# FP4 feed-forward and Mamba block: the rounding's floor divided between GpSimd and VectorE, and partial results of the scan kept in PSUM

### What is the reference?

```python
def fp4_quant_dequant(x):  # blocks of 16
    scale = jnp.maximum(jnp.max(jnp.abs(xb), axis=-1, keepdims=True) / 6.0, 1e-12)
    xn = xb / scale
    idx = jnp.searchsorted(_MID, jnp.abs(xn)) # grid 0, .5, 1, 1.5, 2, 3, 4, 6
    return (_GRID[idx] * jnp.sign(xn) * scale).reshape(shape)

def _L0_ffn_ref(x, w_gate, w_up, w_down):     # 256 -> 704 -> 256
    h = silu(fp4_linear(x, w_gate)) * fp4_linear(x, w_up)
    return fp4_linear(h, w_down)

x = x + 0.5 * _L0_ffn_ref(_layernorm(x), w_gate, w_up, w_down)
x = x + _L0_attn_ref(_layernorm(x), ...)      # x + mamba2(ln(x)), then + mlp(ln(x)), 256 -> 1024 -> 256
x = x + 0.5 * _L0_ffn_ref(_layernorm(x), w_gate, w_up, w_down)
```

### Which lines change?

There are five parts. First, for weights 0 to 3, x of tiles 0 to 3, h of tile 0 and all of tiles 8 to 11, GpSimd makes the floor for its own subtraction, and VectorE takes the maximum inside its sum, in one instruction. For the others VectorE still makes it ahead of both. Second, in step k = 1 GpSimd rounds h of tile 0 ahead of x of tile 3, and in step 2 TensorE and ScalarE take h ahead of x. Third, two operations on the decay's exponent go from VectorE to GpSimd, and a product of 16 columns with one factor per row is written as a product of two tensors. Fourth, in the scan the first and the last sum of y and the mask are written to PSUM, and the state's product has a bank of its own. Fifth, the turned input of the GELU net stays in PSUM, in another bank.

```diff
+        y_part, hu = banks[0], banks[1][0:NS, :]
+        g_mask = sc[:, 2 * P:3 * P]
...
-        d_tr, d_fc, d_pj = (banks[0:2], banks[3:5]), ((banks[0], banks[5]), (banks[3], banks[5])), (banks[1], banks[4])
+        d_tr, d_fc, d_pj = ((banks[6], banks[5]), banks[3:5]), ((banks[6], banks[5]), (banks[3], banks[5])), (banks[1], banks[4])
...
-        def at_least_one_step(dve, magic):
-            return dve.tensor_scalar(magic, magic, 1.5 * MAGIC, None, ALU.max)
+        def at_least_one_step(eng, out, magic):
+            return eng.tensor_scalar(out, magic, 1.5 * MAGIC, None, ALU.max)
+
+        def add_step(dve, out, magic, y):
+            return dve.scalar_tensor_tensor(out, magic, 1.5 * MAGIC, y, ALU.max, ALU.add)
+
+        EARLY_X, EARLY_H, POOL_W = 4, 1, 4
+
+        def with_pool(i, early):
+            return i < early or i >= TILES
...
         def codes_dve(dve, j):
-            ch.done(at_least_one_step(dve, w_magic[j % 3][:, :]))
-            dve.tensor_tensor(w[j][:, :], w_magic[j % 3][:, :], y_w, ALU.add).then_inc(w_codes_ready, 1)
+            if j >= POOL_W:
+                at_least_one_step(dve, w_magic[j % 3][:, :], w_magic[j % 3][:, :]).then_inc(w_step_dve, 1)
+                dve.wait_ge(w_step_dve, j + 1 - POOL_W)
+            add_step(dve, w[j][:, :], w_magic[j % 3][:, :], y_w).then_inc(w_codes_ready, 1)
...
         def codes_pool(pool, j):
-            pool.wait_ge(w_codes_ready, j + 1)
             if j >= 2:
                 pool.wait_ge(w_turned_ready, 2 * (j - 1))
-            pool.tensor_tensor(wq[j % 2][:, :], w_magic[j % 3][:, :], w[j][:, :], ALU.subtract)\
+            magic = w_magic[j % 3]
+            if j < POOL_W:
+                magic = wq[j % 2]
+                pool.wait_ge(w_abs_ready, j + 1)
+                at_least_one_step(pool, wq[j % 2][:, :], w_magic[j % 3][:, :]).then_inc(w_step_ready, 1)
+                pool.wait_ge(w_step_ready, j + 1)
+            pool.wait_ge(w_codes_ready, j + 1)
+            pool.tensor_tensor(wq[j % 2][:, :], magic[:, :], w[j][:, :], ALU.subtract)\
                 .then_inc(w_code_ready, 1)
...
+                if with_pool(i, EARLY_H):
+                    magic = hq
+                    pool.wait_ge(habs_ready, i + 1)
+                    at_least_one_step(pool, hq[:, odd, cols], h_magic[:, odd, cols]).then_inc(h_step_pool, 1)
...
+            if k == 1:
+                take_h()
...
+                if with_pool(i, EARLY_X):
+                    magic = xq
+                    pool.wait_ge(xabs_ready, i + 1)
+                    at_least_one_step(pool, xq[:, par], x_magic[:, par]).then_inc(x_step_pool, 1)
...
-                    ins = dve.tensor_scalar(largest[:, NBH:NBH + NBX], largest[:, NBH:NBH + NBX], f_rstd[:, par, :], None,
-                                            ALU.mult)
+                    ins = dve.tensor_tensor(largest[:, NBH:NBH + NBX], largest[:, NBH:NBH + NBX],
+                                            f_rstd[:, par, :].to_broadcast([P, NBX]), ALU.mult)
...
-            if not starting:
+            if k == 2:
+                turn_h()
+                turn_x()
+            elif not starting:
                 turn_x()
                 turn_h()
...
-        def exponent_dve(dve):
+        def exponent_pool(pool):
...
         def front_pe(pe, ch):
+            pe.wait_ge(mix_ready, ch * 2)
...
         def chunk_pe(pe, ch):
-                pe.wait_ge(yx_used, ch + 1)
-                pe.matmul(yx[0:NS, :], bt[:, 0:NS], dtx_end[:, :, :].rearrange("p h e -> p (h e)"), start=True, stop=True)\
+                pe.matmul(hu, bt[:, 0:NS], dtx_end[:, :, :].rearrange("p h e -> p (h e)"), start=True, stop=True)\
...
         def chunk_dve(dve, ch):
-            dve.wait_ge(ss_ready, ch)
-            dve.tensor_tensor(heads(y), heads(yx), spread(edec[:, 0:NH], HD), ALU.mult).then_inc(yx_used, 1)
+            dve.tensor_tensor(heads(y_part), heads(yx), spread(edec[:, 0:NH], HD), ALU.mult).then_inc(yx_used, 1)
             dve.wait_ge(yx_used, ch + 1)
             dve.wait_ge(skip_ready, ch + 1)
-            yc.done(dve.tensor_tensor(heads(y), heads(y), skip[:, :, :], ALU.add))
+            dve.wait_ge(ss_ready, ch)
+            yc.done(dve.tensor_tensor(heads(y), heads(y_part), skip[:, :, :], ALU.add))
             dve.wait_ge(yi_ready, ch + 1)
-            yc.done(dve.tensor_tensor(y, yi, y, ALU.add))
+            yc.done(dve.tensor_tensor(y_part, yi, y, ALU.add))
...
-            dve.tensor_tensor(yg, y, sz[:, ch, :], ALU.mult).then_inc(yg_ready, 1)
+            dve.tensor_tensor(yg, y_part, sz[:, ch, :], ALU.mult).then_inc(yg_ready, 1)
...
-                dve.tensor_scalar(d_xT[:, kt, :], d_tr[h][kt][:, 0:PT], ln2_wc[:, kt:kt + 1], ln2_bc[:, kt:kt + 1],
+                dve.tensor_scalar(d_tr[h][kt][:, 0:PT], d_tr[h][kt][:, 0:PT], ln2_wc[:, kt:kt + 1], ln2_bc[:, kt:kt + 1],
                                   ALU.mult, ALU.add).then_inc(d_xa_ready, 1)
...
-                dve.tensor_tensor(d_xT_lo[:, kt, :], d_xT[:, kt, :], d_xT_hi[:, kt, :].bitcast(F32), ALU.subtract)\
+                dve.tensor_tensor(d_xT_lo[:, kt, :], d_tr[h][kt][:, 0:PT], d_xT_hi[:, kt, :].bitcast(F32), ALU.subtract)\
```

More of the change, by code:

```diff
@@ L191, in build @@
             H, Hd = mid("H", [NS, NH, HD]), mid("Hd", [NS, NH, HD])
-            g_mask = mid("g_mask", [P, P])
             pre_bt = mid("pre_bt", [P, GROUP, NS])
@@ L198, in build @@
             d_xn, xo = mid("d_xn", [P, PAIR, D]), mid("xo", [P, PAIR, D])
-            d_xT = mid("d_xT", [P, KD, PT])
             d_xT_hi, d_xT_lo = mid("d_xT_hi", [P, KD, PT], F32R), mid("d_xT_lo", [P, KD, PT], F32R)
@@ L259, in build @@
             sem(n) for n in ("xabs", "xcodes", "xcode", "xq_r", "xT_r", "xhi", "xrest", "xlo"))
+        w_step_ready, w_step_dve, x_step_ready, h_step_ready, x_step_pool, h_step_pool = (
+            sem(n) for n in ("w_step", "w_step_dve", "x_step", "h_step", "x_step_pool", "h_step_pool"))
         habs_ready, hcodes_ready, hcode_ready, hq_ready, hT_ready, hhi_ready, hrest_ready, hlo_ready = (
@@ L326, in magnitude, with steps @@
             return act.activation(magic, y, ACT.Abs, scale=MAGIC)
-        def at_least_one_step(dve, magic):
-            return dve.tensor_scalar(magic, magic, 1.5 * MAGIC, None, ALU.max)
+        def at_least_one_step(eng, out, magic):
[5 more added lines that the diff above has]
+            return i < early or i >= TILES
+        def steps(i, early):
+            return i + 1 if i < early else i + 1 - early if i < TILES else early + i - TILES + 1
         def turns_of(j):
@@ L377, in amax_dve @@
         def amax_dve(dve, j):
-            ch = Chain(dve, w_chains[j % 2], j // 2, 5)
+            ch = Chain(dve, w_chains[j % 2], j // 2, 4)
             dve.wait_ge(w_in[j], 16 if jobs[j][2] is None or jobs[j][1] == 0 else 32)
@@ L398, in codes_dve @@
         def codes_dve(dve, j):
-            ch = Chain(dve, w_chains[j % 2], j // 2, 5)
-            ch.k = 4
             dve.wait_ge(w_abs_ready, j + 1)
-            ch.done(at_least_one_step(dve, w_magic[j % 3][:, :]))
-            dve.tensor_tensor(w[j][:, :], w_magic[j % 3][:, :], y_w, ALU.add).then_inc(w_codes_ready, 1)
+            if j >= POOL_W:
+                at_least_one_step(dve, w_magic[j % 3][:, :], w_magic[j % 3][:, :]).then_inc(w_step_dve, 1)
+                dve.wait_ge(w_step_dve, j + 1 - POOL_W)
+            add_step(dve, w[j][:, :], w_magic[j % 3][:, :], y_w).then_inc(w_codes_ready, 1)
         def quantize_act(act, j):
-            act.wait_ge(w_chains[j % 2], j // 2 * 5 + 4)
+            act.wait_ge(w_chains[j % 2], j // 2 * 4 + 4)
             magnitude(act, y_w, w_magic[j % 3][:, :]).then_inc(w_abs_ready, 1)
         def codes_pool(pool, j):
-            pool.wait_ge(w_codes_ready, j + 1)
             if j >= 2:
                 pool.wait_ge(w_turned_ready, 2 * (j - 1))
-            pool.tensor_tensor(wq[j % 2][:, :], w_magic[j % 3][:, :], w[j][:, :], ALU.subtract)\
+            magic = w_magic[j % 3]
[6 more added lines that the diff above has]
+            pool.tensor_tensor(wq[j % 2][:, :], magic[:, :], w[j][:, :], ALU.subtract)\
                 .then_inc(w_code_ready, 1)
@@ L429, in turn_weights_pe @@
                     if u == EARLY:
-                        pe.wait_ge(w_chains[(J - 1) % 2], (J - 1) // 2 * 5 + 4)
-                        pe.wait_ge(x_chain, 3 * 2 + 2)
+                        pe.wait_ge(w_chains[(J - 1) % 2], (J - 1) // 2 * 4 + 4)
+                        pe.wait_ge(x_chain, 2 * 2 + 2)
                 elif held[u]:
@@ L517, in ffn_pool, with take_h @@
             others(1)
+            def take_h():
+                i = k - 1
+                if not within(i):
+                    return
+                if before(k - 3):
+                    pool.wait_ge(hT_ready, 2 * (k - 2))
+                a = BANK if i == LAST else 0
+                cols = slice(a, F)
+                magic = h_magic
+                if with_pool(i, EARLY_H):
+                    magic = hq
```

(76 more changed lines are left out.)

### What did one profiled run look like?

The page is one execution under the profiler, slowest core; times in us unless marked ns, Lnnn a source line. Parts: engine busy times, 40 slices in busy tenths (PEclk is TensorE's granted clock), DMA queues, the critical chain, the costliest instruction groups (busy, mean ns, idle before and its releaser), DMA issues.

```text
span 271.2 us, 3630 instructions; the slowest of 8 cores (266.6 to 271.2 us)
## 1 busy us (share of the span) xinstructions
PE 217.9 (80%) x1170; PEld 170.8 (63%) x1170; DVE 202.3 (75%) x423; ACT 146.8 (54%) x312; POOL 145.0 (53%) x205
## 2 busy tenths in 40 slices
PE   0046769699999996996979989999877968968685
PEld 0024557488789895783756346566777967745684
DVE  4799999968979699569788384788954578775571
ACT  2145454547778677689486643314454563614532
POOL 2376767724876859827774453774320154162530
PEclk9999875959999999899999977999799999979999
DMA  6998100000000000000000000000000000000001
GB/s 157 284 342 253 25 0 0 5 0 0 2 0 0 1 2 0 0 1 2 0 0 19 0 2 1 1 2 0 0 2 1 0 2 0 1 0 0 2 19 58
DMA packets 8050, 8.07 MB, mean 30 GB/s; under 512 B 2592, under 2 KB 7200, under 8 KB 8032
## 3 DMA queue, kind: packets, MB, share of 16 engines
q1 hardware_dynamic: 7216, 7.06, 8.9%
q10 hardware_dynamic: 816, 0.79, 1.0%
HBM read 7.19 MB, written 0.52 MB: 28 GB/s over the span
## 4 chain that ended last, share of the span: by engine, by line
PE 32%; DVE 30%; ACT 14%; POOL 12%; issue 9%; DMA 2%; ACTq 1%; SPq 0%; DVEq 0%; POOLq 0%
PE gu L300 6%; PE gu L302 5%; PE gu L301 5%; POOL hq L545 2%; DVE h_room L577 2%; POOL hq L548 2%; DVE h_room L644 2%; DMA w<-in_L_ffn_w_gate 2%; DVE w L403 2%; PE hT_ps L307 2%; DVE gu L317 2%; ACT d_h L1629 2%; DVE gu L619 2%; POOL own_room L1363 1%; ACT h_room L661 1%
## 5 line engine op out<-in xcount | busy, mean ns | idle before, releaser
L300 PE MATMUL gu<-gu_hi,f_xT_hi 128*128 128x512 f32 (+1 forms) x72 | 31.8, 442 | 3.7 <-DVE h_room L644 2.6
L301 PE MATMUL gu<-gu_lo,f_xT_hi 128*128 128x512 f32 (+1 forms) x72 | 30.1, 418 | 0.0
L302 PE MATMUL gu<-gu_hi,f_xT_lo 128*128 128x512 f32 (+1 forms) x72 | 30.0, 417 | 0.0
L545 POOL TENSOR_TENSOR hq<-h_magic,h_room 128x704 f32<-128x704 bf16 (+1 forms) x12 | 18.6, 1547 | 18.3 <-DVE h_room L644 18.3
L531 POOL TENSOR_TENSOR xq<-x_magic,f_xn 128x256 f32<-128x256 bf16 x12 | 8.3, 693 | 25.0 <-DVE f_xn L636 25.0
L300 PE MATMUL xd<-dn_hi,hT_hi 128*128 128x256 f32 x60 | 18.9, 316 | 1.4 <-ACT hT_lo L719 0.7
L300 PEld LDWEIGHTS gu<-gu_hi,f_xT_hi 128*128 128x128 f32 x72 | 15.5, 215 | 7.2 <-DVE h_room L644 3.3
L307 PE MATMUL gu<-ident,wq 128*128 128x128 f32 x24 | 5.4, 368 | 16.7 <-POOL wq L418 15.3
L301 PE MATMUL xd<-dn_lo,hT_hi 128*128 128x256 f32 x60 | 17.4, 290 | 0.0
L302 PE MATMUL xd<-dn_hi,hT_lo 128*128 128x256 f32 x60 | 17.4, 290 | 0.0
L302 PEld LDWEIGHTS gu<-gu_hi,f_xT_lo 128*128 128x128 f32 x72 | 15.5, 215 | 2.6
(11 more groups left out here) (322 smaller groups left out, 778.6 us busy)
## 6 DMA issues: line engine op xcount, KB each, us to landing
in_raw<-in_L_attn_in_proj_w SPq DMA_DIRECT2D x1, 1160.0 KB, 12.4
fc_raw<-in_L_attn_fc_w SPq DMA_DIRECT2D x1, 1024.0 KB, 17.6
pj_raw<-in_L_attn_proj_w SPq DMA_DIRECT2D x1, 1024.0 KB, 18.9
X<-in_L_attn_x ACTq DMA_DIRECT2D x3, 256.0 KB, 12.6
w<-in_L_ffn_w_down SPq DMA_DIRECT2D x2, 352.0 KB, 9.4
out_raw<-in_L_attn_out_proj_w SPq DMA_DIRECT2D x1, 512.0 KB, 15.5
out_x<-X SPq DMA_DIRECT2D x4, 128.0 KB, 1.7
w<-in_L_ffn_w_gate SPq DMA_DIRECT2D x1, 384.0 KB, 3.6
```

Source lines behind the costliest of these rows:

```text
L300: pe.matmul(out, w_hi, m_hi, start=start, stop=False, skip_group_check=shared)
L301: pe.matmul(out, w_hi, m_lo, start=False, stop=False, skip_group_check=shared)
L302: return pe.matmul(out, w_lo, m_hi, start=False, stop=stop, skip_group_check=shared)
L545: pool.tensor_tensor(hq[:, odd, cols], h_magic[:, odd, cols], h[:, odd, cols], ALU.subtract)\
```

### What were the times without the change?

| what | value |
| --- | --- |
| time, median of 3 runs | 273.07 us (272.73 to 273.19) |
| the profiled execution's own time | 272.96 us |
| span of its slowest core (core 2) | 271.2 us |
| spans of the 8 cores | 266.6 to 271.2 us |
| busy over the span: PE, DVE, ACT, POOL | 217.9, 202.3, 146.8, 145.0 us |
| busy from 13 to 41 us: PE, DVE, ACT, POOL | 17.73, 26.45, 15.00, 19.62 of 28.00 us |
| busy from 150 to 190 us: PE, DVE, ACT, POOL | 37.60, 28.23, 15.30, 21.58 of 40.00 us |
| busy from 230 us to the end | 31.13, 23.96, 16.94, 13.68 of 41.20 us |
| the chain that ended last, by engine | PE 32%, DVE 30%, ACT 14%, POOL 12%, issue 9% |

### Faster or slower?

Slower: a run takes 0.66% more time than it did.

The kernel after takes 274.76 us (median of 20 runs) against 272.99 us for the kernel before in the same comparison (median of 20 runs). The ratio is 1.0066, with a 95% interval of 1.0047 to 1.0085: slower by 0.7%. The profiled execution took 274.45 us, its slowest core (core 5) 272.7 us; the other cores' spans are 270.3 to 272.4 us.

The account below looks back on a forecast made before the run. It took VectorE to lead the chain up to about 54 us, then TensorE's products, a scan waiting on several engines, and a serial end. 273.1 - 2.5 (start) - 1.5 (scan) - 0.7 (end) = 268.4 us, range 265.0 to 272.3.

Parts of the forecast that it names:

- the price of the floor: Start, GpSimd: with no row for it, 1 us estimated per weight and about 6 us for all floors before 54 us.
- The second step: Start, before 54 us: GpSimd nearly as full as VectorE was, yet 2.5 us counted as won.
- The rival named for a slower kernel: Start: GpSimd's floors at 1.66 us per weight make it the bound, scan gives little; about 274.5 us, slower chance 0.09.
- The scan's mechanism: Scan: an operand in PSUM shortens four sums from 1.27 to 0.69 us and eight mixes from 0.93; 1.5 us counted.
- The state's product in a bank of its own: Scan: the separate bank takes a wait out of the state's product; no time counted.
- The gain at the end: Last tiles: three floors of h, 0.26 us each, and one of x leave the chain of waits; 0.7 us.

### Why was the prediction wrong?

**The main cause: the floors that went to GpSimd in the first 61 us made it the engine that the start waits for.** The floor of a 128 x 768 weight took 2.13 us on GpSimd, that of x 0.85 us, that of h of tile 0 2.67 us: 4 x 2.13 + 4 x 0.85 + 2.67 = 14.6 us of new work, and the subtraction behind each weight's floor grew from 1.66 to 1.81 us. Each floor stands in GpSimd's own chain ahead of the subtraction, so VectorE's saving at the same place (0.57 us for a weight) bought nothing. The product of tile 7 started 7.35 us later. With these floors back on VectorE and all else of the change kept, that product started at 101.65 us in place of 108.55, and the kernel took 266.96 us in place of 274.76: 2.1% faster than before the change, where the whole change is 0.7% slower. About 1 us of the 7.35 is TensorE's clock and not GpSimd's own time: from 50 to 70 us its granted clock was 0.74 to 0.83 on the 8 cores, against 0.83 to 1.00 before. The 1 us is an estimate, from cores of one kernel that differ in this: from tile 1's product to tile 2's, the kernel before took 6.5 us at 1.00, 7.8 to 8.2 at 0.91 and 8.8 to 9.1 at 0.83, and the kernel after 13.9 at 0.83 and 14.3 to 14.5 at 0.74.

**The step that failed first was the price of the floor.** The prediction took 1 us for a weight and about 6 us for all floors ahead of 54 us, as less than the 1.66 us of a subtraction of two tensors of the same width. It is dearer: 2.13 against 1.66 us. The nearest row was a subtraction with two operands, and there was no row that showed an operation with one operand of that width on GpSimd; to take 0.6 of it was a guess. The floors of the start took 14.6 us, and where the prediction booked 2.5 us as won there, 7.35 us were lost. The Trainium skill's page "GPSIMD Engine Reference", section 3.1, gives 4497 ns for a two-operand sum of 2048 columns, by which an estimate for 768 columns is 1.69 us; the traces agree for the subtraction, with 1.66 us. For a tight loop its best case is 512 elements in 769 ns, by which an estimate for the floor is 1.15 us; the trace differs, with 2.13 us, and the measurement decides.

**The second step was to count a net win from an engine that is nearly full.** The prediction saw GpSimd become nearly as full as VectorE had been, and still booked a gain. From 10 to 50 us GpSimd went from 27.64 to 36.66 us busy, VectorE from 37.74 to 29.54. The 8.2 us that VectorE got free turned into idle time, since it now waited for a start that GpSimd set. With the weights alone back on VectorE the kernel took 270.23 us: the loss is spread over all the floors in this chain in about the measure of their length (8.5 us of weights cost 3.95 us, 6.1 us of x and h cost 2.95 us), and isn't that of one unlucky place.

**The rival named for a slower kernel had the right mechanism, and its time came out by luck.** It said that GpSimd would become the bound at 1.66 us for each weight, 274.5 us in all; 274.76 us was measured. It was held for unlikely (slower had a chance of 0.09), on the strength of the guessed price. Its time holds only because its errors cancel: a floor of a weight took 2.13 us and not 1.66, the start lost over 7 us and not 3, and the scan gave 5.5 us, far more than the little it allowed.

**The order of h and x is not the cause.** With x ahead of h again and all floors on GpSimd the kernel took 274.24 us. **Nor did the rest of the start bring a gain.** The prediction also took two operations on the decay's exponent, 1.4 us or more, off VectorE there. With them on GpSimd, h first and the floors back on VectorE, tile 1's product started 1.9 us earlier than before the change (50.25 against 52.15 us), but tile 2's at 61.1 against 60.9 and tile 7's at 101.65 against 101.2: what was won was lost again one tile later.

**The scan's mechanism was right, its size was off.** The prediction had the sum of two SBUF tensors in y (its second sum) fall from 1.27 to 0.69 us and the product of decay and mask (the mix) from 0.93 to about the same; measured were 0.69 and 0.68 us. It counted 1.5 us for this; from the first mask to the GELU net's first low part the scan became 5.5 us shorter. Of that, 3.1 us are in the first chunk (12.1 to 9.0 us), where TensorE's granted clock had fallen to the low level, 1.2 GHz (0.60 and 0.55 in the two stretches of 4 us from 158 us on, on the slowest core), and stayed at 1.00 after the change. All 8 cores had 12 us for this chunk before, and 9.0 after. With the mask and the sums put back in SBUF, and the floors on VectorE, the kernel took 270.44 us, 3.5 us more than with them in PSUM, and the clock fell again on all 8 cores. That the fall of the clock takes the greater part was not in the sum, though the trace of before had it: the state's product took 1.97 us in chunk 0 and 1.07 us in chunk 1. Why the fall comes with the mask and the sums in SBUF is not shown. The rest of the 5.5 us is about 0.35 us in each of chunks 1 and 2, and 1.7 us at the end of the scan, of which 1.1 us stay even with mask and sums in SBUF (8.5 against 9.6 us) and belong to other parts, the GELU net's input in PSUM among them; these were not tried alone.

The Trainium skill's page "SBUF — State Buffer", section "Who interferes with whom", states that a VectorE instruction with two inputs in SBUF contends with a GpSimd instruction that reads SBUF. The traces agree: before the change the sum with both inputs in SBUF took 1.46 us in the three chunks where it ran beside GpSimd, and 0.69 us in the fourth, where GpSimd was idle; with one input in PSUM it took 0.69 us in all four, beside GpSimd too.

**The state's product in a bank of its own was left uncounted, and rightly:** with it in the shared bank again, and the start's floors on VectorE, the kernel took 266.78 us, against 266.96 us with it in its own.

**The gain at the end was booked and did not come.** The prediction had 0.7 us for the late floors. With no floor on GpSimd at all the kernel took 266.69 us, against 266.96 us with those of tiles 8 to 11 there: not resolved. They cost 1.5 us where x's rounding is on the chain, and give 1.0 us after that. The stretch from the GELU net to the end is 1.7 us shorter than before even with no floor on GpSimd (39.7 against 41.4 us), and that is a second place where the clock moved: from tile 9's product to tile 10's it took 8.9 to 9.2 us on the 7 cores where TensorE's granted clock fell (0.59 from 240 to 244 us on the slowest), 7.6 on the one where it did not, and 7.6 or 7.7 on 7 of 8 cores with no floor on GpSimd. Which part of the change keeps the clock up there was not tried.

### What carries over to other kernels?

Before an operation moves to another engine, find a row of that engine with the same kind of operation and the same types; where there is none, use the dearest near row and not a fraction of it, and measure the one instruction first. Compare what it costs in the new engine's own chain with what it saves in the old one's: "in parallel" is only a gain while the new engine idles for longer than the work that it takes on. And when a change has parts in different stages, time the parts alone: here a gain of 2%, most of it in the scan, lay hidden under a loss of nearly 3% at the start.

### What did the runs show of the hardware that was not expected?

- On GpSimd a maximum with a constant, from bfloat16 to float32, took 2.13 us for 128 x 768 and 1.97 us for 128 x 704 (2.67 us in the start), and a subtraction of two tensors 1.66 and 1.59 us. One operand less was not cheaper. What of it is the operation and what the types was not tried.
- On VectorE the same maximum inside the sum cost nothing that can be seen at 128 x 768 (0.955 us with it, 0.954 us without), and at 128 x 256 it took 0.40 to 0.42 us in six of eight, against 0.43 without; the other two, 0.47 and 0.88 us, ran beside GpSimd.
- On VectorE, operations of a tensor with a constant or a factor per row can wait long beside GpSimd even on few columns: the one that makes the inverse scale of 60 columns took 1.55 us at 47.7 us in the kernel after, and ended just behind GpSimd's subtraction for weight 5 (49.15 us), where the kernel before had 0.19 us for it. The kernel before lost the time one instruction earlier: a product of 16 columns with one factor per row took 1.21 us there and also ended just behind GpSimd's subtraction. Written as a product of two tensors it takes 0.16 us beside the same subtraction, and the wait has moved to the next instruction.
- The fall of TensorE's clock in the first chunk is no fixed property of the code: with the same scan it came on 0 of 8 cores in the kernel after and with no floor on GpSimd, on 1 of 8 with the weights' floors back on VectorE, on 2 of 8 with all the start's floors back (chunk 0 took 11.9 and 12.1 us there, 9.0 us on the others), and on 3 of 8 with x ahead of h. It came on 3 of 8 with the state's product in the shared bank, and on 8 of 8 with mask and sums in SBUF. The slowest core is the time, so a fall on one core can be enough: with the start's floors back the two cores that had it took 265.7 and 267.3 us, and the other six at most 263.9. What decides between these cores stays open.
